# Six blocks instead of five ahead of the experts, a reordered last block, and an output that is filled with the input and accumulated in DRAM

### What does this kernel compute?

```python
xn = layernorm(x)                        # no weights
# s: a gated linear recurrence, then an MLP, both with residuals
h = rmsnorm(xn, ln1_w)
x_in = h @ w_in.T                        # 256 wide
gate = sigmoid(h @ w_gate.T)
a = sigmoid(a_param + x_in @ w_a.T)
state[t] = a[t] * state[t-1] + sqrt(1 - a[t]**2 + 1e-8) * x_in[t]   # a scan along 1024 tokens
mid = xn + (gate * state) @ w_out.T
h2 = rmsnorm(mid, ln2_w)
s = mid + silu(h2 @ w_mlp_gate.T) * (h2 @ w_mlp_up.T) @ w_mlp_down.T   # 512 wide
# g: 8 experts, the two best of each token, and a shared expert
experts = sum over the 2 best e of softmax share * (silu(xn @ Wg[e]) * (xn @ Wu[e])) @ Wd[e]   # 352 wide
shared = silu(xn @ Sg) * (xn @ Su) @ Sd  # 176 wide
g = silu(experts + shared)
out = x + s * g
```

### Which lines change?

Six blocks run before the experts (`FRONT`), two after. In the last block the shared expert's down product stands among the MLP's up products, and MLP block 6 is added to `s_tok` earlier. SP copies x to the output for blocks 0 to 6 (1.75 MB, DRAM to DRAM) while the rows are scattered; instead of seven accumulating DMAs of x into SBUF and seven stores, POOL issues seven DMAs that accumulate s * g onto the output in DRAM. The expert rows of the last block are summed apart, in `last_results`, which lies in the weights `wd_sb` of the experts, and DVE adds them to the shared result straight from PSUM (`last_shared`), in place of an ACT copy. The last block's output is then (MLP's product) * g + (mid * g + x), in two halves with a store each.

```diff
--- before.py
+++ after.py
@@ -66,7 +66,7 @@
     SLOTS = TILES * P
     LOOPED = (TILES - 2) // 8 * 8
     QT = NT // 4
-    FRONT = 5
+    FRONT = 6
     RING = 8
     BLANKS = 7
     W = P + 2
@@ -243,6 +243,7 @@
         slot = carve(room, routing, [P, E, NT])
         passed = carve(room, routing, [P, TILES, E])
         x_back = room[:, 0 : BLK].rearrange("p (t d) -> p t d", d=P)
+        last_results = wd_sb[:, :, :].rearrange("p e i -> p (e i)")[:, 0:BLK].rearrange("p (t d) -> p t d", d=P)
         x_tile = room[:, NT * P : NT * P + RING * W].rearrange("p (k d) -> p k d", d=W)
 
 
@@ -285,7 +286,6 @@
         carry_done = sem("carry_done")
         r2_done = sem("r2_done")
         product_done = sem("product_done")
-        last_gated_done = sem("last_gated_done")
         up_hi_done = sem("up_hi_done")
         up_lo_done = sem("up_lo_done")
         router_xT_done = sem("router_xT_done")
@@ -351,7 +351,11 @@
         added = [sem(f"added{f}") for f in range(NB)]
         x_again = sem("x_again")
         silu_f_done = sem("silu_f_done")
-        gated = [sem(f"gated{f}") for f in range(NB - 1)]
+        final_done = sem("final_done")
+        prefilled = sem("prefilled")
+        out_added = sem("out_added")
+        last_loaded = sem("last_loaded")
+        last_step = sem("last_step")
         out_stored = sem("out_stored")
 
 
@@ -410,6 +414,9 @@
 
             sp.wait_ge(experts_known, 1)
             sp.dma_start(x_back[:, :, :], xt[:, NT - BT :, :]).then_inc(x_again, 16)
+            sp.dma_start(out[0 : BATCH - 1, :, :], x[0 : BATCH - 1, :, :]).then_inc(prefilled, 16)
+            sp.dma_start(out[BATCH - 1, 0 : BLK, :], x[BATCH - 1, 0 : BLK, :]).then_inc(prefilled, 16)
+
 
 
             def load_tile(t):
@@ -424,13 +431,13 @@
                 sp.wait_ge(tile_back[t % RING], 16 * (t // RING))
                 load_tile(t)
 
-            for f in range(NB):
-                if f < NB - 1:
-                    sp.wait_ge(gated[f], 16)
-                else:
-                    sp.wait_ge(last_gated_done, 1)
-                sp.dma_start(ot[:, f * BT : (f + 1) * BT, :], shared[:, f * BT : (f + 1) * BT, :]).then_inc(out_stored, 16)
-            sp.wait_ge(out_stored, 16 * NB)
+            def store(t0, t1):
+                sp.dma_start(ot[:, t0:t1, :], shared[:, t0:t1, :]).then_inc(out_stored, 16)
+
+            for h in range(2):
+                sp.wait_ge(final_done, 1 + h)
+                store((NB - 1) * BT + h * BT // 2, (NB - 1) * BT + (h + 1) * BT // 2)
+            sp.wait_ge(out_stored, 32)
 
         @block.gpsimd
         def _(pool):
@@ -508,29 +515,29 @@
                     accum_op=ALU.add,
                 ).then_inc(added[f], 16)
 
-            def add_x(f):
-                pool.wait_ge(product_done, f + 1)
-                pool.dma_start(shared[:, f * BT : (f + 1) * BT, :], xt[:, f * BT : (f + 1) * BT, :],
-                               accum_op=ALU.add).then_inc(gated[f], 16)
-
             for k in range(RING):
                 pool.wait_ge(tile_back[k], 16 * -(-(TILES - k) // RING))
             for f in range(FRONT):
                 add_results(f, 0)
             for f in range(FRONT):
                 add_results(f, 1)
-            for c in range(2):
-                add_results(FRONT, c)
-            for f in range(2):
-                add_x(f)
+            pool.dma_start(
+                last_results[:, :, :], moved[(NB - 1) * BLK : NB * BLK, :].rearrange("(t p) d -> p t d", p=P)
+            ).then_inc(last_loaded, 16)
             for c in range(2):
                 add_results(NB - 2, c)
-            for f in range(2, 5):
-                add_x(f)
-            for c in range(2):
-                add_results(NB - 1, c)
-            for f in range(5, NB - 1):
-                add_x(f)
+            pool.wait_ge(last_loaded, 16)
+            pool.dma_start(
+                last_results[:, :, :], moved[TOK + (NB - 1) * BLK : TOK + NB * BLK, :].rearrange("(t p) d -> p t d", p=P),
+                accum_op=ALU.add,
+            ).then_inc(last_loaded, 16)
+
+            pool.wait_ge(prefilled, 32)
+            for f in range(NB - 1):
+                pool.wait_ge(product_done, f + 1)
+                pool.dma_start(ot[:, f * BT : (f + 1) * BT, :], shared[:, f * BT : (f + 1) * BT, :],
+                               accum_op=ALU.add).then_inc(out_added, 16)
+            pool.wait_ge(out_added, 16 * (NB - 1))
 
         @block.tensor
         def _(pe):
@@ -641,15 +648,14 @@
                                          skip_group_check=True)
                 last.then_inc(sh_out_done, 1)
 
-            def mlp_up(b, ahead, shared_end):
+            def mlp_up(b, ahead):
                 pe.wait_ge(h2_lo_done, b + 1)
                 for j in range(IC):
                     if j == 0:
 
                         pe.wait_ge(t_gate_done, b + 1 + min(ahead, 1))
                     if j == 2:
-                        if shared_end:
-                            shared_down(b)
+                        shared_down(b)
                         if ahead > 1:
                             turn_h(b + 2)
                     if j == IC - 1:
@@ -664,7 +670,7 @@
 
 
                 if alone:
-                    pe.wait_ge(shared_done, b + 1)
+                    pe.wait_ge(last_step, 1)
                 else:
                     pe.wait_ge(mid_done, b + 2)
                     pe.wait_ge(mlp_act_done, b * IC + IC)
@@ -717,9 +723,7 @@
                     mlp_down(b - 1, middle=lambda: turn_h2(b))
                 else:
                     turn_h2(b)
-                if not ahead:
-                    shared_down(b)
-                mlp_up(b, ahead, shared_end=ahead)
+                mlp_up(b, ahead)
 
             turn_x(0)
             turn_h(0)
@@ -824,10 +828,7 @@
             e_down(0, TILES - 1)
 
             pe.wait_ge(e_out_done, TILES + 3)
-            run_block(FRONT, projected=1)
-            for b in range(FRONT + 1, NB - 2):
-                run_block(b)
-            run_block(NB - 2, ahead=1)
+            run_block(NB - 2, ahead=1, projected=1)
             run_block(NB - 1, ahead=0)
             mlp_down(NB - 1, alone=True)
 
@@ -965,7 +966,7 @@
                 act.activation(shared[:, bass.ds(b * BT, BT), :].rearrange("p t d -> p (t d)"), bytok[:, :],
                                ACT.Copy).then_inc(shared_done, 1)
 
-            def run_block(b, ahead=2, first=0, finals=(), split=0):
+            def run_block(b, ahead=2, first=0, split=0):
                 q = b * PAIRS + 3
                 if not first:
                     block_x_hi(b)
@@ -986,19 +987,21 @@
                         act.activation(h2_hi[:, :], turned[:, :], ACT.Copy).then_inc(h2_hi_done, 1)
                         if ahead:
                             rec_gate(q)
-                for f in finals:
-                    silu_final(f)
                 if not ahead:
-                    take_shared(b)
-                    silu_final(NB - 3)
-                    silu_final(NB - 2)
+                    for f in range(2, 4):
+                        silu_final(f)
                 for n in range(SC, SC + IC):
                     if split and n >= SC + 2:
                         up_weight_hi(b, n - (SC + 2))
+                    if ahead == 1 and n == SC + IC - 1:
+                        silu_final(0)
                     take_silu(b, n, q + 3 * min(ahead, 1) + n)
                     if n == SC + 1:
                         if ahead:
                             take_shared(b)
+                        else:
+                            for f in range(4, NB - 1):
+                                silu_final(f)
                         if ahead > 1:
                             h_hi(b + 2)
 
@@ -1029,8 +1032,10 @@
                 act.activation(egap[:, :], gap[:, :], ACT.Exp).then_inc(egap_done, 1)
 
             run_block(0, first=1)
-            with act.Fori(1, FRONT) as b:
+            with act.Fori(1, 1 + E // 2) as b:
                 run_block(b, split=1)
+            for b in range(1 + E // 2, FRONT):
+                run_block(b)
 
 
             def e_hi(i, j):
@@ -1073,14 +1078,11 @@
                 e_copy(0, t)
 
 
-            run_block(FRONT)
-            silu_final(0)
+            run_block(NB - 2, ahead=1)
             silu_final(1)
-            run_block(NB - 2, ahead=1, finals=[2])
-            silu_final(3)
-            silu_final(4)
             run_block(NB - 1, ahead=0)
-            silu_final(NB - 1)
+            act.wait_ge(last_step, 1)
+            act.activation(shared[:, NT - BT :, :], shared[:, NT - BT :, :], ACT.Silu).then_inc(silu_f_done, 1)
 
         @block.vector
         def _(dve):
@@ -1380,20 +1382,22 @@
                     product_done, 1
                 )
 
-            def run_block(b, ahead=2, before=1, early_gates=(), late_gates=(), state_free=None, split=0):
+            def run_block(b, ahead=2, before=1, state_free=None, split=0):
 
 
 
                 x_lo(b)
```

(57 more changed lines are left out.)

### What did one profiled run look like?

The page is one execution under the profiler, slowest core; times in us unless marked ns, Lnnn a source line. Parts: engine busy times, 40 slices in busy tenths (PEclk is TensorE's granted clock), DMA queues, the critical chain, the costliest instruction groups (busy, mean ns, idle before and its releaser), DMA issues.

```text
span 396.4 us, 7598 instructions
## 1 busy us (share of the span) xinstructions
PE 347.9 (88%) x2246; PEld 316.1 (80%) x2247; DVE 248.5 (63%) x596; ACT 225.6 (57%) x487; POOL 187.1 (47%) x184
## 2 busy tenths in 40 slices
PE   2895759999899998299999999999999998997792
PEld 2784548878788886299999999999999987877682
DVE  5958789696978969045545545555555459587323
ACT  2899363757668594055555555555555465784540
POOL 6000007787887878224444444444444459213331
PEclk9878797999999999589999999999999999999978
DMA  8999500114131331302212221222222029955938
GB/s 229 302 241 213 99 0 16 48 42 120 47 113 42 82 104 47 74 22 68 69 54 66 68 64 56 67 67 55 65 67 67 34 36 156 115 79 83 173 46 154
DMA packets 53780, 35.16 MB, mean 89 GB/s; under 512 B 5600, under 2 KB 51472, under 8 KB 53760
## 3 DMA queue, kind: packets, MB, share of 16 engines
q1 hardware_dynamic: 36480, 19.44, 21.0%
q0 software_dynamic: 16464, 14.95, 18.6%
q10 hardware_dynamic: 816, 0.52, 0.4%
HBM read 19.16 MB, written 15.74 MB: 88 GB/s over the span
## 4 chain that ended last, share of the span: by engine, by line
PE 49%; POOL 20%; DVE 11%; ACT 9%; issue 7%; DMA 2%; ACTq 0%; DVEq 0%; SPq 0%
POOL slots L472 20%; PE pair L795 12%; PE pair L778 6%; PE pair L786 6%; PE pair L780 6%; PE pair L779 6%; PE turned L760 2%; PE bytok L639 2%; PE bytok L677 2%; DVE state L1192 2%; ACT xn L874 2%; DMA rec_room<-in_L_attn_w_a_dram 1%; PE pair L539 1%; PE pair L541 1%; PE pair L540 1%
## 5 line engine op out<-in xcount | busy, mean ns | idle before, releaser
L472 POOL DMA_INDIRECT slots<-xn,slot_i x64 | 79.9, 1248 | 73.0 <-DVE slot_i L1346 53.9
L495 POOL DMA_INDIRECT moved<-state,room x71 | 68.3, 961 | 91.2 <-DVE state L1538 91.2
L1530 DVE TENSOR_TENSOR act_e<-rec_room,pair 128x352 f32<-128x352 f32 x71 | 37.0, 521 | 46.4 <-ACT rec_room L1044 46.4
L795 PE MATMUL pair<-wd_sb,rec_room 128*128 x426 | 59.1, 275 | 0.7 <-ACT rec_room L1048 0.7
L795 PEld LDWEIGHTS pair<-wd_sb,rec_room 128*128 128x128 f32 x426 | 56.4, 191 | 0.9 <-issue 0.9
L1048 ACT ACTIVATE rec_room<-pair 128x384 f32<-128x384 f32 x71 | 34.9, 492 | 37.6 <-PE pair L786 37.5
L778 PE MATMUL pair<-up_hi,part_hi 128*128 x142 | 52.7, 371 | 0.0
L1044 ACT ACTIVATE rec_room<-pair 128x352 f32<-128x352 f32 x71 | 33.0, 465 | 33.1 <-PE pair L780 31.9
L780 PE MATMUL pair<-up_hi,part_lo 128*128 x142 | 46.5, 328 | 0.0
L779 PE MATMUL pair<-up_lo,part_hi 128*128 x142 | 46.2, 325 | 0.0
L956 ACT ACTIVATE act_room<-pair 128x512 f32<-128x512 f32 (+1 forms) x48 | 28.7, 598 | 29.7 <-PE pair L541 28.7
(11 more groups left out here) (167 smaller groups left out, 745.7 us busy)
## 6 DMA issues: line engine op xcount, KB each, us to landing
room<-slots SPq DMA_DIRECT2D x71, 65.0 KB, 1.8
slots<-results SPq DMA_DIRECT2D x10, 455.0 KB, 9.6
results<-moved POOLq DMA_DIRECT2D x16, 256.0 KB, 6.7
room<-in_L_attn_x_dram SPq DMA_DIRECT2D x9, 256.0 KB, 4.5
out_dram<-results SPq DMA_DIRECT2D x8, 256.0 KB, 2.9
results<-in_L_attn_x_dram POOLq DMA_DIRECT2D x7, 256.0 KB, 5.8
results<-in_L_ffn_Wg_dram SPq DMA_DIRECT2D x8, 176.0 KB, 2.7
results<-in_L_ffn_Wu_dram SPq DMA_DIRECT2D x8, 176.0 KB, 3.1
```

Of the source, the lines that this page charges most:

```text
L472: pool.indirect_dma_start(slots, bass.IndirectOffsetOnAxis(ap=slot_i[:, c, t : t + 1], axis=0), xn[:, t, 0:ROW], None).then_inc(scattered[ ...
L495: pool.indirect_dma_start(moved, bass.IndirectOffsetOnAxis(ap=x_tile[:, t % RING, P : P + 1].bitcast(I32), axis=0), y_tile[:, t % 4, :], N ...
L795: last = pe.matmul(pair[2][:, 1, 0:P], actT[:, j % 2, c * P : (c + 1) * P], wd_flat[:, bass.ds(e * (EC * P) + c * P, P)], start=(c == 0), ...
L1530: dve.tensor_tensor(act_e[:, j % 2, 0:I], silu_e[:, j % 2, :], pair[j % 2][:, 1, 0:I], ALU.mult).then_inc(e_act_done, 1)
```

### How long did it take before?

| | |
|---|---|
| median of 3 runs | 398.62 us (398.3 to 398.9) |
| the profiled execution's own time | 398.18 us |
| its span in the profile | 396.4 us |
| busy: PE, DVE, ACT, POOL | 347.9, 248.5, 225.6, 187.1 us |
| mean granted clock of PE | 0.948 |

### What happened to the run time?

The kernel now needs 3.8% less time.

The changed kernel takes 384.08 us (median of 4 runs, 383.71 to 384.28) against 398.76 us before: 14.7 us less, a ratio of 0.962 (95% interval 0.9584 to 0.9656). The profiled execution took 384.28 us, with a span of 382.5 us. Times in this document are of executions in the fast state; a single one, in the last experiment, was slow and is left out.

What follows compares the result with a forecast made beforehand. It held that the wait for the scatters ahead of the experts and the path behind them matter. About 13 us of gain, less 3 for POOL's queue, left 10 to 11: 388 us, 380 to 395 in 8 cases of 10.

Steps and rivals of the forecast that it cites:

- The block that moves costs less ahead of the experts than it frees behind them: Ahead of the experts: they start about 15 us later, the block's 22.7 us leave the end, a gain of 7.7.
- 2 us more for the clock: First expert tiles: without the idle gap ahead of them they should run at full clock, estimated at 2 us more.
- The last block's order: Last block on PE: with up products first, the pause ahead of the shared down product shrinks, counted as 3 us.
- POOL's queue takes 3 us back: POOL's adds in a shorter stretch: `last_shared` waits for the last, can stall DVE and MLP 1 to 3 us; 3 taken back.
- The output was counted only as a risk: End of kernel: the seven accumulations onto the output come behind POOL's adds and may end after the last store.
- 0.5 us for the shorter final chain: End of the last block: the halves and the shorter final chain give some 0.5 us.
- The strongest way to a slower kernel: Output: DRAM accumulations take 5 us each in series, start only near 372 us, seven end past 405; slower 0.09.

Runs made afterwards that it cites:

- the last experiment: The changed kernel with both the last block's order (on PE and DVE) and the output as before: 393.46 us, median of three, ratio 0.9874 to the kernel before.

### Why was the prediction right, and which of its terms were off?

The change made the kernel faster by 14.7 us, from 398.76 to 384.08 us. The main cause is the sixth block's move into a wait: with five blocks ahead of the experts and all else as changed, the kernel took 392.95 us, so this part is worth 8.9 of the 14.7 us (7.4 in the traces, counted from the end of the fifth block). The last block's new order (5.1 us, measured by undoing it: 389.2 us) and the new output (5.5 us, by undoing it: 389.63 us) are needed for the rest. The three add up to 19.5 us, more than the whole gain; that they act on the same end would explain it, but the kernel with two of them undone did not settle it (see the end of this section).

The prediction was 388 us, 380 to 395, faster. Direction and range held; it was 3.9 us too slow. It added up some 13 us of gain and took 3 off. The traces of the two kernels, from the fifth block's end to the end of the span, give 9.6 us for the move, 5.0 for the last block and -0.1 for the final chain, in sum 14.5. They also differ by 2.3 us lost ahead of the first scatter and 1.75 us won between it and the fifth block's end, both in stretches where PE did the same work and the granted clock differed; that the two nearly cancel (13.9 us between the two executions) is luck. Its steps:

- **The block that moves costs less ahead of the experts than it frees behind them: predicted 7.7 us and 2 us more for the clock, measured 9.6 us between the two traces, and 8.9 us by time when it is undone.** Before, PE stood from 157.3 to 165.0 us until the scattered rows were loaded; afterwards the first tile follows the sixth block directly. The parts were sized a little wrong and made up for each other. Ahead of the experts the sixth block took 21.8 us of PE (157.9 to 179.7), not 22.7. The clock gave 0.8 us, not 2: from the first tile to the residual add of the block behind the experts, 155.32 us before and 154.53 after. Before, the granted clock stood at 0.50 from 165 to 169 us and was back at 1.00 at 171; afterwards it was 1.00, but PE then waited 1.50 us for DVE behind the first tile (179.78 to 181.28). The move alone does not give all of the 9.6 us: with five blocks ahead and all else as changed, the trace from the fifth block's end to the last block's residual add took 205.65 us, between 207.77 before and 198.21 after, so the move accounts for 7.4 and the rest of the change for 2.1. Of this, about 1.3 us are a shorter wait for the scattered rows (6.43 instead of 7.72 us), whose cause is open, and 0.9 the step from block 5's residual add to block 6's (21.80 instead of 22.70 us): in the chain of waits before, the SiLUs of two finished blocks stood for 1.04 us ahead of block 6's step, and they stand elsewhere now.
- **The last block's order: predicted 3 us, measured 5.0 us in the trace and 5.1 us by undoing it.** This term was under-sized by two fifths. Before, PE paused 2.71 us (372.15 to 374.86), and the granted clock then stood at 0.50 from 376 to 382 us; the shared down product took 3.46 us instead of 1.98, and eight steps from one matmul to the next behind it took 0.43 us instead of 0.23. In the changed kernel PE pauses 1.41 us there, and the clock stays at 1.00. So 1.3 of the 5.0 us are the pause, 1.5 the product and most of the rest the matmuls behind it, of which the prediction counted too little. The two values are the levels of 1.2 and 2.4 GHz. The Trainium skill, "TensorE: Matmul & The Clock Gate", section "What's actually happening", has just these two states, and that the clock follows how busy the array has been recently. The traces agree on the two levels: 0.50 behind pauses of 2.02 and 2.71 us at this place and 1.00 behind the one of 1.41. The length of the pause alone does not decide: around 60 us of the same trace of the changed kernel PE paused 2.74 us (58.62 to 61.36) and the clock stayed at 1.00. What is shown is that the clock fell in all four traces with the old place of the shared down product and in none of the three with the new one.
- **POOL's queue takes 3 us back: measured 0.** This was the step that failed outright. `last_shared`, the addition on DVE that needs the last block's expert rows, was to wait for them and stall DVE; their last load landed at 368.5 us (issued at 362.76, 5.7 us to land), and DVE reached the addition at 369.53, after waiting 0.66 us for PE's shared down product, not for the DMA. The queue was indeed fuller: twelve additions took 16.6 us to issue, and the second addition for block 6 waited 6.4 us for the first to land. But nothing on the path needed them so soon.
- **The output was counted only as a risk, with 0.5 us for the shorter final chain; it is worth 5.5 us when it is undone.** Between the two kernels it can't be seen: from the last DVE instruction to the end, 4.67 us before and 4.75 after. It shows only when the rest of the change stays: then this stretch is 9.62 us. The last addition of x is issued at 375.8 us and lands 8.8 us later, at 384.6, and the store of its block has to wait for it and lands at 387.2. The last block's own stores, ready at 378.9, stand behind that store in SP's order until 385.0 and 385.6, which costs at most another 0.9 us. Filling the output in advance turns an addition and then a store into one transfer that nothing waits for except the end. So the output buys no time of its own: it keeps the end from taking back what the earlier blocks gained.
- **The strongest way to a slower kernel was seven accumulations onto DRAM at 5 us each, one after the other from 372 us on.** Each did take about that long (4.7 to 7.3 us from issue to landing), but the first was issued at 365.8 us, they overlap, and the last landed at 380.0 us (374.7 + 5.4), 0.9 us ahead of the last store (377.8 + 3.1). With the destination in DRAM the median landing was 5.8 us, the same as for the additions of x into SBUF before the change. The Trainium skill, "DMA: Bandwidth & Descriptors", section "SWDGE vs HWDGE vs iDMA", says that a DMA can accumulate only when GpSimd issues it; all seven stand in POOL's queue here, and no run tried another engine.

Open: how far order and output overlap when both are undone. The kernel with both as before took 393.5 us (389.4, 393.5 and 393.8), 9.4 more than the changed kernel, which speaks for separate costs, while its trace from the first scatter to the end is 326.6 us against 324.9 and 324.2 for each alone and 319.3 for the changed kernel, which speaks for shared ones.

### What carries over to other kernels?

When work moves from the end into a wait further ahead, price it by the wait that it fills, and then follow the transfers that it leaves behind into a shorter end: here the gain stood only because a two-step output (add, then store) had become one step. Compare traces from an event that the change can't touch, and stretch by stretch; in the five kernels with six blocks ahead the stretch from the first scatter to the last block's residual add agreed within 0.15 us, while their spans moved by several microseconds ahead of that event. Look at the granted clock behind such an event too: between the kernels with five blocks ahead and those with six, some 2 us of difference lay in a stretch where PE did the same work. A part that shows no time between before and after can still be worth 5 us, which only undoing it alone tells.

### What did the runs show of the hardware that was not expected?

- The same instructions ahead of the first scatter took 60.6 to 64.3 us in seven profiled executions; the granted clock between 20 and 40 us was 0.84 in five of them and 0.73 and 0.76 in the two slowest.
- A pause of PE of 2.02 us in the last block, with PE busy on both sides, was followed by a granted clock of 0.50 up to 367.8 us, about 3 us; one of 2.71 us in the same place by slow matmuls until 371.2 us; one of 1.41 us by none. Yet a pause of 2.74 us ahead of the first scatter of the changed kernel, and one of 3.12 us (46.59 to 49.71) in the kernel before, were followed by 1.00 until the next pause at least.
- The landing of an accumulating DMA of 256 KB has no fixed price: 4.6 us for the last one into SBUF before the change (150 GB/s moved between 388 and 393 us), 8.8 us for the same one in the kernel with the output as before (215 to 249 GB/s between 376 and 384 us), and 5.3 and 5.4 us for the last two onto DRAM (191 GB/s between 374 and 380 us). How much of this is the traffic and how much the destination is not shown.
